# Next p ahead of the cubic, tanh from the unclamped q, and a PSUM bank for the router logits

**Trace summary.** How to read it: one execution, slowest core, us unless ns; L and a number is a source line. 1 busy time by engine, 2 the same in 40 slices (tenths; PEclk the granted TensorE clock), 3 DMA queues, 4 the chain that set the end, 5 groups by cost and what they waited for, 6 DMA issues and landing times.

```text
span 346.6 us, 9659 instructions
## 1 busy us (share of the span) xinstructions
PE 287.8 (83%) x2711; PEld 158.7 (46%) x2711; DVE 262.1 (76%) x1137; ACT 227.3 (66%) x1022; POOL 141.1 (41%) x364
## 2 busy tenths in 40 slices
PE   3345477678798989998999989998999899999994
PEld 2222233344355545554455545554555445554442
DVE  1687679987989859876887788786887698776450
ACT  5789776986677676766667667665775767653220
POOL 3554345553235444443445335443444444410000
PEclk9999999999989999999999999999999999999999
DMA  6997670503532222412333233323332133154353
GB/s 158 249 250 189 195 241 11 147 0 99 86 62 47 50 44 58 63 38 46 61 61 61 45 61 61 61 45 61 61 61 42 34 66 67 32 71 83 61 86 67
DMA packets 83324, 28.41 MB, mean 82 GB/s; under 512 B 76866, under 2 KB 82788, under 8 KB 83300
## 3 DMA queue, kind: packets, MB, share of 16 engines
q1 hardware_dynamic: 83300, 28.13, 39.6%
HBM read 12.39 MB, written 1.05 MB: 39 GB/s over the span
## 4 chain that ended last, share of the span: by engine, by line
issue 48%; POOL 20%; PE 13%; DVE 9%; ACT 4%; POOLq 2%; DMA 2%; SPq 1%; DVEq 0%; ACTq 0%
POOL th_lo L428 7%; PE ps_gate L862 4%; PE ps_up L862 3%; POOL mixed L442 3%; PE ps_out L899 3%; POOL d_less_p L418 3%; POOL p_most L446 2%; POOL q_lo L460 2%; DVE wg_lo L697 2%; PE ps_out L901 2%; DVE wu_lo L697 1%; POOL p_part L420 1%; DMA hidT<-hid 1%; POOL mixed L438 1%; DVE cubic L639 1%
## 5 line engine op out<-in xcount | busy, mean ns | idle before, releaser
L428 POOL TENSOR_TENSOR th_lo<-th,th_hi 128x64 f16<-128x64 f32 x128 | 44.3, 346 | 100.5 <-ACT th L509 100.5
L899 PE MATMUL ps_out<-wd,hidT 128*128 128x512 f16 x224 | 77.5, 380 | 0.8 <-DMA hidT<-hid 0.8
L757 DVE SCALAR_TENSOR_TENSOR hid<-ps_up,comb,silu 128x96 f32<-128x96 f32 (+2 forms) x288 | 68.8, 298 | 6.6 <-issue 3.3
L854 PE MATMUL ps_scan<-th_lo,coup_hi 128*128 128x32 f16 x256 | 43.1, 182 | 25.9 <-POOL th_lo L428 25.7
L901 PE MATMUL ps_out<-wd,hidT 128*128 128x256 f16 x224 | 61.2, 273 | 0.0
L849 PE MATMUL ps_scan<-th_hi,coup_hi 128*128 128x32 f16 x256 | 44.8, 182 | 19.2 <-ACT th_hi L508 13.5
L508 ACT ACTIVATE th_hi<-y 128x64 f16<-128x64 f32 x96 | 24.3, 253 | 53.2 <-DVE y L675 52.1
L767 DVE TENSOR_TENSOR hid<-hid 128x256 f16<-128x256 f32 x112 | 44.6, 430 | 12.5 <-ACT hid L573 12.4
L566 ACT ACTIVATE silu<-ps_gate 128x512 f32<-128x512 f32 x56 | 32.6, 582 | 24.0 <-PE ps_gate L862 24.0
L849 PEld LDWEIGHTS ps_scan<-th_hi,coup_hi 128*128 128x128 f16 x256 | 25.7, 100 | 44.2 <-ACT th_hi L508 26.3
L850 PE MATMUL ps_scan<-th_hi,coup_hi 128*128 128x32 f16 x256 | 43.9, 178 | 0.0
(11 more groups left out here) (104 smaller groups left out, 725.7 us busy)
## 6 DMA issues: line engine op xcount, KB each, us to landing
stage_g<-in_L_ffn_w_gate_dram SPq DMA_DIRECT2D x8, 384.0 KB, 5.9
stage_u<-in_L_ffn_w_up_dram SPq DMA_DIRECT2D x8, 384.0 KB, 6.4
stage_d<-in_L_ffn_w_down_dram SPq DMA_DIRECT2D x4, 768.0 KB, 6.8
out_dram<-x_tok SPq DMA_DIRECT2D x32, 32.0 KB, 1.6
x_tok<-in_x_dram SPq DMA_DIRECT2D x4, 224.0 KB, 6.1
hidT<-hid SPq DMA_TRANSPOSE x56, 3.1
stage_g<-in_L_ffn_ws_gate_dram SPq DMA_DIRECT2D x2, 256.0 KB, 3.1
stage_u<-in_L_ffn_ws_up_dram SPq DMA_DIRECT2D x2, 256.0 KB, 3.0
```

Source lines behind the costliest of these rows:

```text
L428: tt(th_lo[:, :, :], th[:, :, :], th_hi[:, :, :], sub).then_inc(th_lo_ok, 1)
L757: last = stt(out=hid[:, g % HS, a:b], in0=up_bank(g)[:, a:b], scalar=CSCALE if e is None else comb[:, e:e + 1], in1=silu_slot(g)[:, a:b], ...
L854: mm(acc, coup_hi[:, 0, to], th_lo[:, 0, :], start=False, stop=False)
L899: mm(ps_out[:, :], hidT[:, g, i, :], wd[:, tile, :, :].rearrange("p a h -> p (a h)"), start=(g == 0 and i == 0), stop=False, skip_group_ch ...
```

**Timings so far.**

| what | before |
|---|---|
| median of 3 runs (lowest to highest) | 349.04 us (348.44 to 350.54) |
| profiled execution: time / span | 348.73 us / 346.6 us |
| granted TensorE clock, mean | 0.994 |
| TensorE busy | 287.8 us (83%) |
| VectorE busy | 262.1 us (76%) |
| ScalarE busy | 227.3 us (66%) |
| GpSimd busy | 141.1 us (41%) |
| chain of waits, by engine | issue 48%, POOL 20%, PE 13%, DVE 9%, ACT 4% |

**Task.**

```python
def _derivative(q, p, drive, coupling, bias):
    i_couple = jnp.tanh(q) @ coupling.T
    dq = q - q ** 3 / 3.0 - p + drive + i_couple + bias
    dp = EPSILON * (q + ALPHA - BETA * p)
    return (dq, dp)
# scan over 32 steps; _rk4_step calls _derivative four times, then clips q and p to [-20, 20]
# q0 = p0 = cond (32 x 256); drive = x; every q is kept
shared = jax.nn.silu(x @ ws_gate) * (x @ ws_up) @ ws_down
probs = jax.nn.softmax(x @ router_w, axis=-1)            # 32 experts
topw, topi = jax.lax.top_k(probs, 4)                     # normalised to sum 1, scattered into combine
g = jnp.einsum('th,ehi->eti', x, w_gate)
u = jnp.einsum('th,ehi->eti', x, w_up)
routed = jnp.einsum('eti,te,eih->th', jax.nn.silu(g) * u, combine, w_down)
out = x_in + shared + routed                             # x above is the scan's q
```

**Modification.** The fourth stage forms `p_raw` and `p_now` ahead of the cubic instead of between and behind the later operations; ScalarE scales the new p ahead of the layer's work of that stage instead of behind it. For a step's first stage the two tanh read `q_raw`, ahead of the clamp, while the square and what follows still wait for the clamped `q_new`. The logits get a PSUM bank of their own; they are computed behind the coupling of the chunk's first stage, and the coupling of the second no longer waits for the router. In the first chunk the transposes of x and the drives move one stage earlier.

```diff
@@ -157,7 +157,7 @@
         ps_up = [pb(f"ps_up{i}", [P, GC]) for i in range(3)]
         ps_out = pb("ps_out", [P, 2 * H])
         ps_scan = pb("ps_scan", [P, GC])
-        ps_logit = ps_scan[:, SW:SW + E]
+        ps_logit = pb("ps_logit", [P, GC])[:, 0:E]
         ps_coupled = ps_scan[:, 0:SW].rearrange("p (n b) -> p n b", n=NH)
 
 
@@ -504,9 +504,16 @@
                                          ACT.Identity, scale=DT / 2, bias=bias_dt[:, n:n + 1]).then_inc(drive_ok, 1)
 
             def tanh(c, s, k):
-                act.wait_ge(y_ok, c * STG + 4 * s + k + 1)
-                nc.scalar.activation(th_hi[:, :, :], arg(s, k), ACT.Tanh).then_inc(th_hi_ok, 1)
-                nc.scalar.activation(th[:, :, :], arg(s, k), ACT.Tanh).then_inc(th_ok, 1)
+                n, of = c * STG + 4 * s + k, arg(s, k)
+                if k == 0 and not (first(c) and s == 0):
+                    act.wait_ge(raw_ok, c * SPC + s)
+                    of = q_raw[:, :, :]
+                else:
+                    act.wait_ge(y_ok, n + 1)
+                nc.scalar.activation(th_hi[:, :, :], of, ACT.Tanh).then_inc(th_hi_ok, 1)
+                nc.scalar.activation(th[:, :, :], of, ACT.Tanh).then_inc(th_ok, 1)
+                if k == 0:
+                    act.wait_ge(y_ok, n + 1)
                 nc.scalar.activation(sq[:, :, :], arg(s, k), ACT.Square).then_inc(sq_ok, 1)
 
             def scaled(to, of, by):
@@ -593,6 +600,8 @@
                             drive_of(0)
                             p_scaled(0)
                         y_scaled(c, s, k)
+                        if k == 3:
+                            p_scaled(c * SPC + s + 1)
                         if k == 0 and s > 0:
                             q_high(c, s - 1)
                     if ffn and i == 0:
@@ -602,14 +611,12 @@
                         route_tanh(c - 1)
                     for piece in pieces[i]:
                         split_high(piece)
-                    if scan and not ffn and i > STG - NC:
-                        drive_of(i - (STG - NC))
+                    if scan and not ffn and STG - NC <= i < STG - 1:
+                        drive_of(i + 1 - (STG - NC))
                     if ffn and before:
                         ffn_work(c - 2, SCALAR[i + STG])
                     if ffn:
                         ffn_work(c - 1, SCALAR[i])
-                    if scan and k == 3:
-                        p_scaled(c * SPC + s + 1)
 
             chunk(0, True, False, HIGH_PIECES[0])
             chunk(1, True, True, HIGH_PIECES[1], before=False)
@@ -635,6 +642,14 @@
 
             def before_coupling(c, s, k):
                 n, done = c * STG + 4 * s + k, c * SPC + s
+                if k == 3:
+                    dve.wait_ge(p_most_ok, done + 1)
+                    dve.wait_ge(y_ok, n + 1)
+                    stt(out=p_raw[:, :, :], in0=arg(s, 3), scalar=NEXT_Y4, in1=p_most[:, :, :],
+                        op0=ALU.mult, op1=ALU.add).then_inc(p_raw_ok, 1)
+                    dve.wait_ge(p_raw_ok, done + 1)
+                    ts(p_now[:, :, :], p_raw[:, :, :], (CLAMP - PSHIFT) * DT / 2, (-CLAMP - PSHIFT) * DT / 2,
+                       ALU.min, ALU.max).then_inc(p_now_ok, 1)
                 dve.wait_ge(sq_ok, n + 1)
                 stt(out=cubic[:, :, :], in0=sq[:, :, :], scalar=-CUBE[k], in1=arg(s, k), op0=ALU.add, op1=ALU.mult)\
                     .then_inc(cubic_ok, 1)
@@ -648,10 +663,6 @@
                     dve.wait_ge(mixed2_ok, done + 1)
                     stt(out=x_last[:, :, :], in0=mixed2[:, 0, :, :], scalar=1 / 3, in1=y3_by[:, 0, :, :],
                         op0=ALU.mult, op1=ALU.add).then_inc(x_last_ok, 1)
-                elif k == 3:
-                    dve.wait_ge(p_most_ok, done + 1)
-                    stt(out=p_raw[:, :, :], in0=arg(s, 3), scalar=NEXT_Y4, in1=p_most[:, :, :],
-                        op0=ALU.mult, op1=ALU.add).then_inc(p_raw_ok, 1)
                 dve.wait_ge(cubic_ok, n + 1)
                 if k == 0:
                     dve.wait_ge(x_first_ok, done + 1)
@@ -662,10 +673,6 @@
                 rest = (x_first[:, :, :], mixed[:, 0, :, :], x_third[:, :, :], x_last[:, :, :])[k]
                 stt(out=base[:, :, :], in0=cubic[:, :, :], scalar=-CQ[k] / 3, in1=rest,
                     op0=ALU.mult, op1=ALU.add).then_inc(base_ok, 1)
-                if k == 3:
-                    dve.wait_ge(p_raw_ok, done + 1)
-                    ts(p_now[:, :, :], p_raw[:, :, :], (CLAMP - PSHIFT) * DT / 2, (-CLAMP - PSHIFT) * DT / 2,
-                       ALU.min, ALU.max).then_inc(p_now_ok, 1)
 
             def after_coupling(c, s, k):
                 n, done = c * STG + 4 * s + k, c * SPC + s
@@ -831,18 +838,16 @@
                 last.then_inc(xT_mm, 1)
 
             def logits(f):
+                if not first(f):
+                    pe.wait_ge(route_step, LINKS * (f - 1) + 2)
                 for n in range(NH):
                     last = mm(ps_logit, q_new[:, n, :, :].rearrange("p s b -> p (s b)"), router[:, n, :],
                               start=(n == 0), stop=(n == NH - 1))
                 last.then_inc(logit_mm, 1)
 
-            def couple(c, s, k, route):
+            def couple(c, s, k):
                 n = c * STG + 4 * s + k
                 pe.wait_ge(th_hi_ok, n + 1)
-                if route == "logits":
-                    logits(c - 1)
-                elif route == "picked":
-                    pe.wait_ge(route_step, LINKS * (c - 1) + 2)
                 for m in range(NH):
                     to = slice(m * P, (m + 1) * P)
                     acc = ps_scan[:, m * B:(m + 1) * B]
@@ -909,12 +914,13 @@
                     pe.wait_ge(drive_ok, NH * NC)
                 for i in range(STG):
                     s, k = i // 4, i % 4
-                    if scan and not ffn and i > STG - NC:
-                        x_transposed(i - (STG - NC))
+                    if scan and not ffn and STG - NC <= i < STG - 1:
+                        x_transposed(i + 1 - (STG - NC))
                     if scan:
-                        couple(c, s, k, {ROUTE_PICK - 1: "logits", ROUTE_PICK: "picked"}.get(i) if ffn else None)
-                    elif ffn and i == ROUTE_PICK - 1:
+                        couple(c, s, k)
+                    elif ffn and i == 0:
                         pe.wait_ge(y_ok, NC * STG + 1)
+                    if ffn and i == 0:
                         logits(c - 1)
                     if ffn and before:
                         for kind, g, j in MATRIX[i + STG]:
```

**Estimate beforehand.** Two close bounds were assumed: TensorE, nine tenths busy, and the scan's chain handing it the next coupling late. Hand-over 10 us and bank 6 us made 16 us, about 7 us reaching the end: 342 us, range 334 to 350.

**Outcome.** Run time stayed within half a per cent, up by 0.31%.

The change made the kernel slightly slower: 350.06 us (median of 20 runs, 349.38 to 351.40) against 348.72 us, a ratio of 1.0031 with a 95% interval of 1.0018 to 1.0043. Measured is 1.3 us more where 7 us less was forecast.

The account below looks back on a forecast made before the run.

Parts of the forecast that it names:

- The hand-over of p: Fourth stage to next step: GpSimd gets the scaled p earlier, 0.3 us for each of 32 steps, 10 us.
- The first link: In the step shown, p_now ends near 194.95 and ScalarE's scaling of p near 195.63, 0.62 us earlier.
- Tanh's 0.26 us against q's delay: Tanh reading unclamped q hides the clamp's 0.26 us; p ahead of the cubic delays q about as much; counted zero.
- The bank: TensorE's wait for the router's top-8, 0.9 us a chunk, goes with the logits' own bank: 6 us over seven chunks.
- Somewhat under half should reach the end: Of 16 us, about 7 reach the end: TensorE has little idle time left, VectorE's order still holds some stages.
- The other side: Silu behind the scaling delays tanh 0.3 us in some 24 steps, stalls gate banks: 356 us; slower by over 1%, 0.11.

**Why the prediction was wrong.**

**The main cause.** With the scaling of p put back behind the layer's work on ScalarE, and all else of the change kept, the kernel took 347.66 us against 350.06: 2.4 us, more than the whole slowdown. In the fourth stages ScalarE used to run a weight split, and a silu or drives (0.5 to 0.8 us each), in the time in which the next p was not there yet. The change puts the wait for p ahead of them, so they run between the scaling and the next tanh. In the traces 1.45 of the 2.4 us lie in the first chunk, where two fourth stages grew by 0.69 and 0.54 us, and 0.58 us behind the last tanh. In the second and third chunk single stages grew by up to 0.86 us, but others became shorter and 0.26 us was left. VectorE's wait for silus rose from 1.9 to 5.3 us, and was 1.9 again with the scaling put back.

VectorE's new order cost about 1.3 us more, in the traces all of it in the second chunk. About half of that chunk's loss is collisions with GpSimd; most of the rest lies where TensorE was slow, and why it was slow there is not shown. Against these stand 1.5 us won by the earlier drives with the bank, and 0.8 us by tanh from the unclamped q. Each part was measured on top of the others, so 2.4 + 1.3 - 1.5 - 0.8 = 1.4 us must give the measured loss and proves nothing by itself; in another order the shares could differ.

**The hand-over of p: 0.3 us for each of 32 steps, 10 us.** This step failed. The first link was right: in the step that the prediction used, the scaling ends 0.57 us earlier, forecast 0.62. It was wrong to take this for a shorter chain, since the same scaling came ahead of the silu that tanh waits behind. In a steady chunk, four steps of four stages, the scaling's new place, added last, changed the fourth stage of the first step by nothing, of the second by +0.34 us, of the third by +0.34 with -0.40 in the stage behind it, and of the last, which the prediction used, by -0.23 (3.00 to 2.77 us from tanh to tanh). So the chunk went from 36.28 to 36.31 us. Where the silu had been done before p came, 0.15 us was forecast as won; where it used to run while p was awaited, 0.34 was lost. Both orders of p together brought 0.06 us a steady chunk (36.37 to 36.31) instead of 1.2.

**Tanh's 0.26 us against q's delay, counted as zero.** The two were not of a size. q starts 0.96 instead of 0.52 us after VectorE's first operation, 0.44 us later, since p_raw with p_now, then the cubic, `base` and q are dependent pairs that can no longer alternate. This later q cost nothing in a steady chunk (36.37 to 36.28 us with VectorE's new order), and came with 1.9 us in the second chunk. Tanh from the unclamped q alone brings 0.18 us a steady chunk, 0.8 us in all.

**The bank: 0.9 us for each of seven chunks, 6 us.** The wait was real and went, but it was not last. The prediction named what hid it, VectorE's router operations ahead of the cubic, and still counted the wait in full. With the bank and the drives alone a steady chunk took 36.55 us against 36.56; with the scan moved ahead of the router on VectorE, that stage fell from 2.34 to 1.55 us. Even then 0.49 us came back in the next stage, where the router's chain went on.

**"Somewhat under half should reach the end", with TensorE as the limit.** The share was a guess at one limit. With 1.5 us of TensorE's work taken out of each chunk a steady chunk fell by 0.35 us, and with 2.3 us of VectorE's (16.3 us over seven chunks) by 0.44 us, so most of what is taken off one engine does not reach the end.

**The other side.** The prediction's strongest counter-argument, the silu behind the scaling, named the right mechanism, at three times its price (7 us against the 2.4 us measured). It was priced in the steady steps, where what two stages lose others give back, and not in the first chunk, whose splits and drives stand in the same place. The first chunks were not looked at, and the earlier drives were given no term: the first chunk's last stage took 4.12 us before and 2.54 us with the drives and the bank alone.

**The clock.** It does not explain the loss. At a mean granted clock of 0.99 or more the change took 349.83 us (median of 11 executions) and the kernel before 348.47 (22), 1.4 us apart; at 0.985 or less the two are not apart (349.9 to 351.4 us in 8, 350.1 to 350.8 in 4). The change has a stretch at a mean granted clock of 0.57 of full speed, mostly its 1.2 GHz level, right after a wait of 1.26 us on TensorE for a late tanh; but the kernel before has one too, later. Busy time by engine, instructions, granted clock, DMA share and GB/s; the change and then the kernel before:

```profile
64.50:68.50 4.00, 4.00 (x29) 1.75 (x30) 3.64 (x12) 3.43 (x13) 2.17 (x4) 0.57 0.00 0
```

```profile
95.00:100.00 5.00, 4.25 (x33) 2.16 (x34) 3.68 (x14) 4.40 (x15) 2.41 (x7) 0.66 0.13 26
```

**What to carry to other kernels.**

When an operation is moved ahead on an engine that works in program order, price what it is moved ahead of: work that filled the wait for its input now stands behind that wait, and whoever needs that work, or the next link of the chain, pays. Before a removed wait is counted, look in the same stage for the engine whose last operation comes just as late; here VectorE's queue hid a 0.9 us wait of TensorE completely. Look at the first chunks as well as the steady ones: here a steady chunk became 0.25 us shorter and the first three together 1.8 us longer, which decided the sign.

**What the runs showed of the hardware.**

A VectorE operation of two SBUF inputs that takes 0.21 us alone took 0.74 us when it started just behind a GpSimd operation of 0.73 us, and ended with it; moving operations by a few tenths of a microsecond can make or undo such collisions. On VectorE, operations of 128x64 that depend on each other start 0.25 us apart (p_raw, p_now) and independent ones about 0.11 us (p_now, cubic), so pulling a dependent pair together costs the time that an alternating order hides.

TensorE's stretches at its 1.2 GHz level (granted clock 0.50) fell at another place in each of four kernels that differ little, near 66, 70, 75 and 97 us, and one stage inside such a stretch took 3.31 instead of 1.89 us. In one trace matmuls of 512 columns started 0.43 us apart between 45.5 and 48.1 us and 0.22 us apart behind that, while the profile's granted clock read 1.00 for both.
